# The value convolution of a four-layer kernel's first layer moves from VectorE into TensorE's accumulation

**Profile.** One profiled execution on the slowest core, in us unless ns is written; L12 is line 12 of the kernel. 1 busy time (PEld: TensorE's weight loads), 2 busy tenths in 40 slices (PEclk: granted clock), 3 DMA queues, 4 the chain that ended last, 5 costly groups with the idle time before them and its releaser, 6 DMA issues. The chain is left out here.

```text
span 859.4 us, 19748 instructions
## 1 busy us (share of the span) xinstructions
PE 666.9 (78%) x7348; PEld 531.1 (62%) x7348; DVE 617.4 (72%) x1703; ACT 356.6 (42%) x843; POOL 353.1 (41%) x511
## 2 busy tenths in 40 slices
PE   5496999999976656899999988455799930985996
PEld 2285777777755445687777767453678920453685
DVE  7995577777757583877777775285646973798985
ACT  4843122222221255566666653255224620764421
POOL 4440344444440646455555505602764773020211
PEclk9797899999999595899999999867799975897999
DMA  3002100000000404940000024400648713100001
GB/s 60 1 0 69 44 3 3 3 3 3 3 2 2 85 1 146 154 129 11 9 6 9 9 73 122 129 31 14 190 125 238 226 57 113 37 1 0 1 19 32
DMA packets 61973, 46.49 MB, mean 54 GB/s; under 512 B 17041, under 2 KB 55394, under 8 KB 61890
## 3 DMA queue, kind: packets, MB, share of 16 engines
q1 hardware_dynamic: 58114, 37.60, 18.0%
q0 software_dynamic: 3776, 7.78, 2.6%
HBM read 31.90 MB, written 18.71 MB: 59 GB/s over the span
## 5 line engine op out<-in xcount | busy, mean ns | idle before, releaser
L1851 ACT ACTIVATE l1a_weights<-l1a_score,l1a_low_top 128x128 f32<-128x128 f32 (+1 forms) x256 | 90.2, 424 | 36.3 <-DVE l1a_low_top L1883 31.6
L1883 DVE TENSOR_REDUCE l1a_low_top<-l1a_score 128x2 f32<-128x512 f32 (+1 forms) x96 | 66.1, 689 | 50.0 <-PE l1a_score L1760 49.2
L1710 POOL TENSOR_TENSOR l1a_q_of<-l1a_q_rows,l_quad_of 128x1024 fp32r<-128x1024 f32 x32 | 59.9, 1893 | 37.8 <-ACT l1a_q_rows L1840 37.8
L1906 DVE COPY l1a_weightsT<-l1a_flip 128x512 f32<-128x512 f32 x96 | 65.4, 681 | 0.9 <-PE l1a_flip L1795 0.8
L1757 PE MATMUL l1a_score<-l1a_k_rows,l1a_q_of 128*128 128x128 f32 (+1 forms) x256 | 54.1, 317 | 12.2 <-ACT l1a_weights L1851 9.9
L1795 PE MATMUL l1a_flip<-eye,l1a_weights 128*128 128x128 f32 x384 | 60.0, 281 | 0.1
L1383 POOL DMA_INDIRECT l_done<-l2e_done,l2r_rows x47 | 46.2, 983 | 25.9 <-DVE l2e_done L2816 17.0
L1757 PEld LDWEIGHTS l1a_score<-l1a_k_rows,l1a_q_of 128*128 128x128 f32 x256 | 39.1, 206 | 27.1 <-ACT l1a_weights L1851 19.3
L1795 PEld LDWEIGHTS l1a_flip<-eye,l1a_weights 128*128 128x128 f32 x384 | 48.0, 146 | 3.3 <-issue 1.0
L3226 POOL TENSOR_TENSOR l3t_h<-l3t_level,l3t_scale 128x704 f32<-128x704 f32 x8 | 11.1, 1385 | 73.2 <-DVE l3t_level L3337 58.6
L929 POOL TENSOR_TENSOR l0s_shared<-l0s_own,l0s_grown 128x512 f32<-128x512 f32 x16 | 17.2, 1073 | 55.1 <-DVE l0s_by_tokens_in L1038 43.6
(11 more groups left out here) (582 smaller groups left out, 1986.9 us busy)
## 6 DMA issues: line engine op xcount, KB each, us to landing
l2e_w<-l2e_joined SPq DMA_DIRECT2D x47, 192.0 KB, 3.4
l1e_w<-l1e_joined SPq DMA_DIRECT2D x23, 256.0 KB, 3.2
l_rows<-l1r_rows SPq DMA_DIRECT2D x2, 1472.0 KB, 16.9
l2e_joined<-in_l_wgu SPq DMA_DIRECT2D x1, 2048.0 KB, 10.8
l2e_mixed<-l_done SPq DMA_DIRECT2D x8, 256.0 KB, 5.5
l_rows<-l1r_rows SPq DMA_DIRECT2D x1, 1483.5 KB, 10.6
l2r_rows<-l_rows SPq DMA_DIRECT2D x1, 1105.0 KB
l2r_rows<-l_rows SPq DMA_DIRECT2D x1, 1040.0 KB, 7.3
```

The costliest lines, as they stand in the source:

```text
L1710: nc.gpsimd.tensor_tensor(q_of[i][:, 4 * g:4 * g + 4, :], rep(q_rows[:, g, :], 1, 4), rep(lat.quad_of[:, 0, 0:4], 2, L), ALU.mult).then_in ...
L1851: last = nc.scalar.activation(weights[s % 2][:, n * width:(n + 1) * width], score[s % 2][:, n * width:(n + 1) * width], ACT.Exp, bias=low_ ...
L1883: nc.vector.tensor_reduce(low_top[:, s % 2, 0:len(heads)], score[s % 2][:, :].rearrange("p (h k) -> p h k", k=key_tiles * P), AX.X, ALU.ma ...
L1906: nc.vector.tensor_copy(weightsT[s % 4][:, :], flip[s % 2][:, :]).then_inc(moved, 1)
```

**Starting point.**

| what | value |
|---|---|
| time, median of 3 | 865.69 us (861.59 to 866.2) |
| the profiled execution: time, span | 861.13 us, 859.4 us |
| granted TensorE clock, mean | 0.885 of full speed |
| busy share: PE, DVE, ACT, POOL | 78%, 72%, 42%, 41% |
| VectorE busy, 20 to 70 us | 48.5 us of 50 |
| end of l0_project, start of the scan | 76.5 us |

**Reference program.**

```python
def short_conv(x, w):                      # w: (128, 4), one row of taps per feature
    xT = jnp.transpose(x, (0, 2, 1))
    y = lax.conv_general_dilated(xT, w[:, None, :], window_strides=(1,), padding=[(KSZ - 1, 0)], feature_group_count=x.shape[-1], ...)
    return jnp.transpose(y + xT, (0, 2, 1))
...
q = l2norm(jax.nn.silu(short_conv(hidden_states @ Wq.T, cq)).reshape(b, l, H, HD))
k = l2norm(jax.nn.silu(short_conv(hidden_states @ Wk.T, ck)).reshape(b, l, H, HD))
v = jax.nn.silu(short_conv(hidden_states @ Wv.T, cv)).reshape(b, l, H, HD)
lr = jax.nn.softplus(hidden_states @ Wlr.T + BASE_LR).reshape(b, l, H, 2)
...
# the ternary branch of the same layer, on the same normalised input
scale = jnp.maximum(act_scale, 1e-05)
x_int = jnp.clip(jnp.round(x / scale), -QB, QB)
x_dq = jnp.nan_to_num(x_int * scale, nan=0.0, posinf=10000.0, neginf=-10000.0)
```

**Patch.** The value weights are transposed, scaled per feature by each of the four taps, and transposed back, which gives four weight matrices. TensorE then makes the convolved values directly: in each chunk one product of all 512 columns and six shifted products (three shifts, two batches) accumulate in the bank. ScalarE's SiLU reads the values from PSUM, and twelve VectorE instructions and four of ScalarE's go. ScalarE takes four scalings and one copy in their stead, and bends the values ahead of the roots. VectorE's order changes: two of the four quantisations now stand before the first reciprocal, and two after the normalising. Three waits of TensorE change with it.

```diff
--- before.py
+++ after.py
@@ -352,7 +352,7 @@
         def sb(n, shape):
             return local.enter_context(nc.sbuf_tensor(f"l0p_{n}", shape, F32))
 
-        conv = [sb(f"conv{j}", [P, BANKS, 2, L]) for j in range(3)]
+        conv = [sb(f"conv{j}", [P, BANKS, 2, L]) for j in (Q, K)]
         square = [sb(f"square{i}", [P, B, L]) for i in range(2)]
         norm = sb("norm", [P, 2, L])
         soft, rates = sb("soft", [P, 3, 2, L]), sb("rates", [P, 2, L])
@@ -362,6 +362,8 @@
         LEVELS, ROUND, LIMIT = 127.0, 1.5 * 2.0 ** 23, 1e4
         near, far = (local.enter_context(nc.psum_tensor(f"l0p_{n}", [P, BANKS, CH], F32)) for n in ("near", "far"))
         bank_of = {K: near, Q: far, V: near}
+        scaledT, by_tap = sb("scaledT", [P, TAPS, P]), sb("by_tap", [D, TAPS, P])
+        tap_bank = far[:, 3, :]
         stats, mean_var = sb("stats", [P, NT, 6]), sb("mean_var", [P, NT, 2])
         std, rstd, eps_col = sb("std", [P, NT]), sb("rstd", [P, NT]), sb("eps_col", [P, 1])
 
@@ -373,11 +375,14 @@
         tap_ready = core.sem("l0p_tap_ready")
         rates_made, rates_read, rate_in, rate_soft = (core.sem(f"l0p_{n}") for n in ("rates_made", "rates_read", "rate_in", "rate_soft"))
         rates_ready, widened, rates_moved, rates_kept = (core.sem(f"l0p_{n}") for n in ("rates_ready", "widened", "rates_moved", "rates_kept"))
-        raw, tapped, convolved = ([core.sem(f"l0p_{n}{j}") for j in range(3)] for n in ("raw", "tapped", "convolved"))
+        raw = [core.sem(f"l0p_raw{j}") for j in range(3)]
+        tapped, convolved = ([core.sem(f"l0p_{n}{j}") for j in (Q, K)] for n in ("tapped", "convolved"))
         v_ready, silued, squared, summed = (core.sem(f"l0p_{n}") for n in ("v_ready", "silued", "squared", "summed"))
         rooted, inverted, scattered, normed = (core.sem(f"l0p_{n}") for n in ("rooted", "inverted", "scattered", "normed"))
         v_turned, v_kept, k_turned, k_kept = (core.sem(f"l0p_{n}") for n in ("v_turned", "v_kept", "k_turned", "k_kept"))
         weights_laid = core.sem("l0p_weights_laid")
+        weights_turned, weights_scaled, taps_turned, taps_kept = (
+            core.sem(f"l0p_{n}") for n in ("weights_turned", "weights_scaled", "taps_turned", "taps_kept"))
         norms_drawn, rates_drawn = core.sem("l0p_norms_drawn"), core.sem("l0p_rates_drawn")
         dve_order, pool_order, scale_in = core.sem("l0p_dve_order"), core.sem("l0p_pool_order"), core.sem("l0p_scale_in")
 
@@ -427,6 +432,18 @@
                         nc.tensor.matmul(bank_of[j][:, c, :], weights, core.xnT[:, c * CH:(c + 1) * CH],
                                          start=True, stop=True).then_inc(raw[j], 1)
 
+                def project_values():
+                    for c in range(NC):
+                        nc.tensor.matmul(near[:, c, :], by_tap[:, 0, :], core.xnT[:, c * CH:(c + 1) * CH],
+                                         start=True, stop=False, skip_group_check=True)
+                        for back in range(1, TAPS):
+                            for t in range(CH // L):
+                                first = c * CH + t * L
+                                last = nc.tensor.matmul(near[:, c, t * L + back:(t + 1) * L], by_tap[:, back, :],
+                                                        core.xnT[:, first:first + L - back], start=False,
+                                                        stop=back == TAPS - 1 and t == CH // L - 1, skip_group_check=True)
+                        last.then_inc(raw[V], 1)
+
                 def turn_set(j, bank, s):
                     for n in range(4):
                         last = nc.tensor.transpose(bank[:, n * P:(n + 1) * P], fast.of_group(j, s // 4, s % 4 * 4 + n), core.eye[:, :])
@@ -482,6 +499,9 @@
                     project(K, [c])
                     if c + 2 < NC:
                         turn_x(c + 2)
+                pe.wait_ge(x_taken, NC)
+                nc.tensor.transpose(tap_bank[:, 0:P], fast.project[:, V, :, :].rearrange("p h d -> p (h d)"),
+                                    core.eye[:, :]).then_inc(weights_turned, 1)
                 for r in range(2):
                     for half in range(2):
                         for quad in range(4):
@@ -491,16 +511,22 @@
                                                     core.xnT[:, b * L:(b + 1) * L], start=half == 0, stop=half == 1)
                 last.then_inc(rates_made, 1)
                 pe.wait_ge(rates_read, 1)
-                project(Q)
+                project(Q, range(NC - 1))
+                pe.wait_ge(weights_scaled, 1)
+                for back in range(TAPS):
+                    last = nc.tensor.transpose(tap_bank[:, back * P:(back + 1) * P], scaledT[:, back, :], core.eye[:, :])
+                last.then_inc(taps_turned, 1)
+                pe.wait_ge(taps_kept, 1)
+                project(Q, [NC - 1])
                 pe.wait_ge(convolved[K], BANKS)
-                project(V)
+                project_values()
                 pe.wait_ge(norms_drawn, 1)
                 pe.wait_ge(convolved[Q], BANKS)
                 sum_squares(0)
                 sum_squares(1)
                 scatter_norms(0, 0)
                 scatter_norms(0, 1)
-                pe.wait_ge(convolved[V], 1)
+                pe.wait_ge(v_ready, 2)
                 pe.wait_ge(rates_drawn, 1)
                 pe.wait_ge(rates_ready, 1)
                 for at in range(4):
@@ -512,7 +538,7 @@
                                             fast.token_sel[:, :, :, 0].rearrange("p g h -> p (g h)"), start=True, stop=True)
                 last.then_inc(rates_moved, 1)
                 pe.wait_ge(fast.cleared, 4)
-                pe.wait_ge(convolved[V], BANKS)
+                pe.wait_ge(v_ready, 4)
                 turn_values(range(2))
                 scatter_norms(1, 0)
                 turn_values(range(2, 4))
@@ -523,8 +549,8 @@
 
             @block.scalar
             def _(act):
-                def tap(j):
-                    for bank in range(BANKS):
+                def tap(j, banks=range(BANKS)):
+                    for bank in banks:
                         act.wait_ge(raw[j], bank + 1)
                         nc.scalar.mul(conv[j][:, bank, :, :].rearrange("p t l -> p (t l)"), bank_of[j][:, bank, :],
                                       fast.tap_last[:, j:j + 1]).then_inc(tapped[j], 1)
@@ -543,9 +569,9 @@
                     nc.scalar.sqrt(norm[:, i, :], far[:, i, 0:L]).then_inc(rooted, 1)
 
                 def bend_values(g):
-                    act.wait_ge(convolved[V], 2 * (g + 1))
+                    act.wait_ge(raw[V], 2 * (g + 1))
                     for half in range(2):
-                        own = conv[V][64 * half:64 * half + 64, 2 * g:2 * g + 2, :, :].rearrange("p n t (c l) -> p (n t) c l", l=CK)
+                        own = near[64 * half:64 * half + 64, 2 * g:2 * g + 2, :].rearrange("p n (t c l) -> p (n t) c l", t=2, l=CK)
                         nc.scalar.activation(fast.half(V, half, slice(4 * g, 4 * g + 4)), own, ACT.Silu).then_inc(v_ready, 1)
 
                 def root_x(c):
@@ -573,18 +599,25 @@
                 tap(K)
                 act.wait_ge(rates_made, 1)
                 nc.scalar.copy(soft[:, 0].rearrange("p r l -> p (r l)"), far[:, 0, :]).then_inc(rates_read, 1)
-                tap(Q)
+                act.wait_ge(weights_turned, 1)
+                for back in range(TAPS):
+                    tap_of = fast.tap_last[:, V:V + 1] if back == 0 else fast.taps[:, V, TAPS - 1 - back:TAPS - back]
+                    last = nc.scalar.mul(scaledT[:, back, :], tap_bank[:, 0:P], tap_of)
+                last.then_inc(weights_scaled, 1)
+                tap(Q, range(BANKS - 1))
+                act.wait_ge(taps_turned, 1)
+                nc.scalar.copy(by_tap[:, :, :].rearrange("p t f -> p (t f)"), tap_bank).then_inc(taps_kept, 1)
+                tap(Q, [BANKS - 1])
                 act.wait_ge(rate_in, 1)
                 nc.scalar.activation(soft[:, 1], soft[:, 1], ACT.Exp).then_inc(rate_soft, 1)
                 act.wait_ge(rate_soft, 1)
                 nc.scalar.activation(soft[:, 1], soft[:, 1], ACT.Ln, bias=1.0).then_inc(rate_soft, 1)
-                tap(V)
                 silu(0, K)
                 silu(1, Q)
+                bend_values(0)
+                bend_values(1)
                 root(0)
                 root(1)
-                bend_values(0)
-                bend_values(1)
                 act.wait_ge(rates_moved, 1)
                 nc.scalar.copy(fast.state_rate[:, :, :, :].rearrange("p a r c -> p (a r c)"), near[:, 0, 0:P]).then_inc(rates_kept, 1)
                 nc.scalar.copy(fast.token_rate[:, :, 0, :], near[:, 0, P:P + NCK * H].rearrange("p (c h) -> p c h", h=H)).then_inc(rates_kept, 1)
@@ -676,17 +709,17 @@
                 dve.wait_ge(rate_soft, 2)
                 order.settle()
                 nc.vector.tensor_tensor(rates[:, :, :], soft[:, 1], soft[:, 2], ALU.add).then_inc(rates_ready, 1)
```

(8 more changed lines are left out.)

**After the run.** Change in run time: +0.9%.

| what | before | after |
|---|---|---|
| time, median of 11 runs each | 863.25 us (861.59 to 866.2) | 870.17 us (866.85 to 875.75) |
| ratio after / before | | 1.009, 95% interval 1.0071 to 1.0108 |
| the profiled execution: time, span | 861.13 us, 859.4 us | 872.16 us, 869.5 us |
| VectorE: first reciprocal starts | 46.2 us | 54.9 us |
| end of l0_project, start of the scan | 76.5 us | 81.9 us |

The first stage alone grew by 81.9 - 76.5 = 5.4 us, out of a difference of 870.17 - 863.25 = 6.9 us of the medians. VectorE has 9 us of work less in it, and ends later.

What follows compares the result with a forecast made beforehand. The prediction took VectorE, which hardly idles, to bound the stage until the scan starts at 76.5 us. It summed 865.7 + 6 - 3 = 868.7 us and predicted 868.5 us, range 858 to 874.

Steps and rivals of the forecast that it cites:

- +6 for the stage: First stage, up to the scan's start: it would end near 82 us instead of 76.5, counted as 6 us later.
- One VectorE operation gets through per GpSimd instruction: First stage, quantisations beside GpSimd's multiply and four memsets: both would end near 55.5 us instead of 44.5.
- The delay reaches the end of the stage through the first reciprocal: First reciprocal would end near 57.3 us, norms scatter 9.3 us later, VectorE idle about 4 us, stage end near 82.
- TensorE's extra products, some 10 us, cost nothing: First stage: some 10 us of added matmuls would fall where TensorE waited for the queries, at no cost.
- What the freed 8.95 us are worth: First stage, VectorE: the value convolution, 8.95 us, leaves its queue; two quantisations fill the hole; no separate gain stated.
- A credit of 3 us for a better clock at the start of the scan: Scan start: with TensorE idle under 2 us, first matmuls may run at full clock, worth up to 3.5 us, 3 counted.
- The way to a faster kernel: First stage: quantisations end by 45 us, stage closes 5 us earlier, scan clock better, 858 us; chance of faster 0.27.

**Why the prediction was right on the direction, and which term failed.**

The prediction was 868.5 us in a range of 858 to 874, slower as the likeliest outcome; measured were 870.17 us against 863.25. The figure lies closer than the forecast change does, and that is luck. The forecast was 3 us more than before (+6 for the stage, -3 for the clock), and 6.9 us were measured; it was counted from 865.7 us, the median of three runs, where eleven gave 863.25.

The main cause of the 0.9% is that two quantisations were put ahead of the first reciprocal, into the time in which GpSimd multiplies and clears. Runs show both halves of this. The order: with VectorE's order put back and the convolution left on TensorE the kernel took 862.91 us against 861.06 (ratio 1.0021, interval 0.9992 to 1.005, clear of the 1.0071 to 1.0108 of the change); with only VectorE's order changed, and the convolution left on VectorE, it took 868.68 (ratio 1.0092). GpSimd: with the changed order kept, but its four memsets moved ahead, it took 861.67 (ratio 1.0008, interval 0.9977 to 1.004). In the run with only the order changed GpSimd added 2.5 us to the quantisations' own 6.8 us; in the changed kernel it added 10.5.

Point by point:

- **One VectorE operation gets through per GpSimd instruction.** Right, beside the multiply and the four memsets. The prediction took this from a single instruction of the trace before, 1.99 us instead of 0.43 beside a memset. After the change five operations took 3.99, 1.99, 1.99, 2.10 and 1.99 us beside one multiply and four memsets. Both quantisations ended at 54.85 us (predicted 55.5; 44.5 without GpSimd). With GpSimd's work moved away from them they took 6.8 us instead of 17.3, and ended at 44.0 us. The Trainium skill, "SBUF — State Buffer", section "Who interferes with whom", says that VectorE in a 2-port performance mode and GpSimd lock one pair of SBUF ports for a whole instruction, and that whichever comes second waits fully. The traces agree with that rule, with 3.99 us for an operation of 0.49 us; the mode and the ports themselves no trace shows. The same section says that a VectorE instruction with at most one SBUF input outside these modes does not contend. The query convolution, which reads PSUM, one tensor in SBUF and a column of taps, agrees, with 8.96 us beside the memsets and 8.96 us without them.
- **The delay reaches the end of the stage through the first reciprocal.** Right in its path and end; one step in between was off. The reciprocal started at 54.88 us instead of 46.2, the scattering of the norms 8.7 us later (predicted 9.3), VectorE idled 4.24 us between the normalisings (predicted about 4), and the scan started at 81.9 us (predicted 82). The sum closes: 8.7 us of delay, less the two quantisations that no longer follow the first reciprocal (5.0 us with its scale between the reciprocals, 3.4 us at the end), plus 5.1 us in which VectorE now waits for TensorE's scattering, is 5.4 us, by which the stage grew. (The predicted 82 us are 5.5 us after 76.5; it counted them as 6.) What was off is that TensorE would need its old time from the first to the second scattering. It needed 11.2 us instead of 9.5 (56.68 to 67.91 against 48.01 to 57.48), as it had stood idle for 10.6 us and its first sixteen products then ran largely at half clock, 6.10 us instead of 3.72.
- **TensorE's extra products, some 10 us, cost nothing.** Right in size and effect. All products for the values took 14.0 us (25.18 to 39.16 us) where the plain projection had taken 3.7, so 10.3 us more, besides 0.6 us for four transposes. They lay for the most part where TensorE had idled for 9.93 us, and with VectorE's order put back the stage ended at 76.35 us against 76.5, so they were not on the path. They also kept the clock up, which the prediction had not counted: from 39 to 42 us it was 1.00 instead of 0.50. The head sums started at 39.0 us instead of 38.2, took 7.07 us instead of 9.59, and so ended 1.7 us earlier.
- **What the freed 8.95 us are worth.** The prediction did not price the move without the new order. As the kernel stands, it is worth nothing: with the order put back VectorE idled 9.05 us, waiting until 46.3 us for ScalarE's root (the square root that the first reciprocal reads). Before, the root was ready at 44.7 us and VectorE was 1.5 us late for it. In the changed kernel ScalarE bends the values (4.13 us) ahead of the roots, which makes the root later and the wait longer. Roots ahead of the values were not tried, so this does not show that the freed time is worth nothing under every order of ScalarE. Work that runs unhindered in the freed time did turn part of it into an earlier end: with GpSimd's memsets and multiply moved away the stage ended at 72.34 us, 4.1 us ahead of before (859.14 us, ratio 0.997, interval 0.9936 to 1.0003).
- **A credit of 3 us for a better clock at the start of the scan.** Wrong; this is the step that failed. The prediction put the half clock there down to 5.8 us of idle TensorE, and supposed that after less than 2 us of idle the first matmuls would run at full clock. The idle time fell to 2.2 us, a little over what was forecast, and the granted clock was 1.00 in the 6 us ahead of it, but it was 0.51 in the first 7 us of the scan and 0.50 in the 5 us after. In the run with GpSimd's work moved away it was 1.00 ahead and 0.53 behind, though TensorE was busy for 6.92 of those 7 us. So an idle time of 2.2 us did not keep the clock full. What came back is 0.2 us instead of 3: from the scan's start to the start of its last GpSimd product passed 175.1 us before (76.5 to 251.6) and 174.9 after (81.9 to 256.8). What in the scan's first matmuls (128x64 with a weight load each) lets it fall was not tried.
- **The way to a faster kernel: GpSimd delays the quantisations little, the stage closes 5 us earlier, the clock is better, 858 us.** The run with GpSimd's work moved away made its first condition true. The quantisations ended at 44.0 us and the stage 4.1 us earlier than before, but the clock did not follow, and the kernel gained 1.9 us (859.14 against 861.06), not the 7.7 us from 865.7 to 858.

Without the false credit the sum would have been +6 us, beside +6.9 measured. The stage accounts for 5.4. The other 1.5 us stay open. From the start of the scan's last GpSimd product to the next layer's projection the profiled executions took 42.0 us before and 44.6 us after, but also 44.7 us in the run with VectorE's order put back, whose stage ended as before, and 42.4 us in the run with only the order changed, whose stage ended late. I take that part for chance; it was not isolated. Against it speaks that in all four experiments, too, the median lies 0.8 to 2.2 us above what the end of the stage gives; as all four are compared with the same runs of the kernel before, that can be one error of its median.

**What to carry to other kernels.**

VectorE tensor-scalar operations on SBUF of under 0.5 us got through once per GpSimd instruction of 1.8 to 3.9 us beside them: price a slot by what GpSimd does in it. Put no series of such operations ahead of an instruction on which other engines wait, or move GpSimd's work into a stretch where VectorE reads PSUM. Taking work from the busiest engine pays only where its next instruction is not bound by another engine: look for what ends last in front of it (here a root at 46.3 us, behind ScalarE's 4.13 us on the values) before crediting the freed time.

**What the runs showed of the hardware.**

The held-back time counts as busy: in the 17.6 us in which VectorE ran 6.8 us worth of quantisations, this window (columns: length, busy PE PEld DVE ACT POOL, granted clock, DMA share, GB/s) shows it busy for 17.20 us, and the waits list nothing for it. The tell-tale is one instruction with a length that does not fit its shape.

```profile
37.30:54.90 17.60, 8.77 (x41) 7.41 (x39) 17.20 (x16) 9.08 (x9) 15.05 (x11) 0.90 0.00 0
```

Both sides pay, but unequally: four memsets went from 7.36 to 8.03 us, 0.17 us each, while the operations between them went from under 0.5 to 2 us. And TensorE's granted clock, full in the last 6 us of the stage, in which the engine was busy for 3.44 us, was half (0.51) in the scan's first 7 us, in which it was busy for 6.96 us. Between 39 and 42 us it was 1.00 with the value products just ahead, and 0.50 in the kernel before, where TensorE had idled for 9.93 us.
